# Perceiver cross-attention: scores on two 64-row halves of the array, keys stacked through DRAM, key blocks two at a time

## The chip, the cores and the metric

The kernel runs on one core of one Trainium2 chip. The metric is the device time of one execution in microseconds (us), median of three runs. A core has TensorE (PE: matmuls, with PEld for the loads of their stationary operand), VectorE (DVE), ScalarE (ACT), GpSimd (POOL) and SyncE (SP), which here only issues transfers.

## The reference, cut to what matters

```python
# x: (32, 64, 128) queries; ctx: (32, 1601, 96) keys and values; 16 heads of width 8
q = x_normed @ Wq + bq            # per batch 64 x 128
k = ctx @ Wk + bk                 # per batch 1601 x 128
v = ctx @ Wv                      # bv is added after the attention
s = einsum("bqhd,bkhd->bhqk", q, k) / sqrt(8)
a = softmax(s) @ v                # per batch and head
x = x + a @ Wo + bo               # then a gated linear attention, an FFN and a slot router on 2048 tokens
```

32 batches go through the cross-attention. What follows it works on 2048 tokens of width 128 and is not touched by the change.

## The kernel before, in words

All of it is one program with the order of every engine written by hand. After a short opening (projection of the first batch's keys, a norm, the queries) comes a loop over 16 pairs of batches (`pe_body`, `act_batch`, `dve_body`, one turn of the loop being batches 2j and 2j+1, called u = 0 and u = 1), and after that the rest of the network.

A batch has 1601 keys, cut into 13 blocks of 128 (`KBL`, the last has 65). For each block:

- `pe_scores` (L433) computes the scores of all 16 heads and 64 queries, 1024 columns. A head has only 8 rows, so queries lie in a block diagonal operand, `q_bd`, and keys in `k_stack`. Both are kept as a high and a low half-precision part. There are four groups g of four heads; 128 rows of contraction are 32 head rows (4 heads x 8) times four products of a key part with a query part; the moving operand has 4 heads x 64 queries = 256 columns. Four matmuls of 256 columns per block, into two of four PSUM banks (`par` alternates).
- `act_batch` (L470) takes one exponential over the 128 x 1024 scores into `p_sb`, of which there are two.
- `pe_pv` (L403) multiplies by the values: 8 matmuls in float32 of 128 columns, on four 32-column groups of the array, accumulated in bank 4 + u. The profile counts each float32 matmul as two instructions.

The values operand has a column of ones, so the sum of the softmax comes with it. `pe_gather` (L378) and `dve_gather` gather a pair's result once per pair.

The keys and values of the next batch are made in the same loop, in eight "turns" per batch (`TURNS`, `pe_next`): four chunks of 512 keys (`pe_keys` L330) and four groups of four blocks of values (`pe_values` L338), into banks 6 and 7 in alternation. VectorE empties them: `dve_keys` writes the high and the low part (L347, L349) to `k_parts`, `dve_values` (L370) to `v_sb`. SP then waits for the last key chunk and issues 16 copies within SBUF (`stack_keys`, L360), each of 32 rows, from `k_parts` to `k_stack[1 - u]`. PE waits for them (`k_stacked`) at the next batch's block 0. SP also loads the context (L689). POOL builds `q_bd` from `q_stack` once a batch (L384).

On PE the order inside a block is: scores of block i+1, the turn if there is one, a gather if there is one, values product of block i. Scores of block n wait for the exponential of block n-2 (`exp_done`); the values product of block n waits for its own exponential.

Of the kernel before, what the change touches and what calls it, by code (L numbers as in the profile page):

```python
# [20 lines left out]
P = 128  # L21
# [18 lines left out]
NSTACK = 16  # L40
# [13 lines left out]
def pack():  # L54
# [3 lines left out]
             ("head_mask", P, H), ("row_mask", P, 4), ("bias_a", P, 4)]  # L58
# [26 lines left out]
def perceiver(nc, x_t, ctx_t, w_a, w_b, out_t):  # L85
    with ExitStack() as stack:
# [55 lines left out]
        q_bd = [halves(H * NQ).rearrange("p (g h q) -> p g h q", g=4, h=4) for _ in range(2)]  # L142
        p_start = used[0]
        p_sb = [carve(H * NQ) for _ in range(2)]
        o_sb = carve(4 * P)
        fast_end = used[0]
        q_parts = halves(2 * TOK).rearrange("p (a t) -> p a t", a=2)

        used[0] = p_start
        first_squares = carve(TOK)  # L150
        used[0] = k_stack0
# [18 lines left out]


# [153 lines left out]
        def turn(b, i):  # L325
            return UNITS * b + 8 + i
# [5 lines left out]
        def pe_values(u, g, bank, half=None):  # L332

            blocks = list(range(4 * g, min(4 * g + 4, NB)))
            for i in blocks if half is None else blocks[2 * half:2 * half + 2]:
                k0, n = KBL[i]
                o = (i - 4 * g) * P
                mm = PE.matmul(ps[0:n, bank, o:o + P], ctx_sb[u][:, k0:k0 + n], w("x_wv"), start=True, stop=True)  # L338
            return mm

        def dve_keys(dve, c, bank, stacked, high):
# [3 lines left out]
            if stacked is not None and c == 0:  # L345
                dve.wait_ge(s["k_stacked"], stacked)
# [16 lines left out]
        def stack_queries(queue, g):  # L363
            for c in range(4):
                queue.dma_start(q_stack[32 * c:32 * c + 32, g, :], q_parts[32 * g:32 * g + 32, c // 2, :])\
                    .then_inc(s["q_stacked"], 16)
# [15 lines left out]
        def q_blocks(b, u):  # L382

            return G.tensor_tensor(q_bd[u], q_stack[:, :, bass.ds(b * NQ, NQ)].unsqueeze(2).broadcast_to([P, 4, 4, NQ]),  # L384
                                   w("row_mask").unsqueeze(1).unsqueeze(3).broadcast_to([P, 4, 4, NQ]), ALU.mult)
# [6 lines left out]
        def pe_pv(pe, j, u, i):  # L392
            b = 2 * j + u
            n, par, rows = NB * b + i, (NB * u + i) % 2, KBL[i][1]
            pe.wait_ge(s["exp_done"], n + 3)
            if i == 0:
                pe.wait_ge(s["turn_out"], turn(b, 0) + 2)
# [3 lines left out]
            for h in range(PAIRS):  # L401
                c, r = h % 4, h // 4
                mm = PE.matmul(ps[32 * c:32 * c + 32, 4 + u, r * P:(r + 1) * P], v_sb[u][0:rows, i, h, :],  # L403
                               p_sb[par][0:rows, h * P:(h + 1) * P], start=(i == 0 and r == 0),
# [5 lines left out]
        def pe_next(pe, j, u, t, half):  # L410

            b = 2 * j + u
            if t == 0:
                pe.wait_ge(ctx_in[1 - u], 16 * (j + 1 + u))
            if half != 1:
                pe.wait_ge(s["turn_out"], turn(b, t) + 1)
            if t < 4:
                mm = pe_keys(1 - u, t, 6 + t % 2)
            else:
                mm = pe_values(1 - u, t - 4, 6 + t % 2, half)  # L420
            if half != 0:
                mm.then_inc(s["turn_ps"], 1)

        def pe_scores(pe, b, u, i):

            n, par = NB * b + i, (NB * u + i) % 2
            if i == 0:
                pe.wait_ge(s["q_ready"], b + 1)
                pe.wait_ge(s["k_stacked"], 16 * NSTACK * (b + 1))
# [14 lines left out]
        def pe_body(pe, j, first=False, last=False):  # L444

            for u in range(2):
                b = 2 * j + u
                final = last and u == 1
                for i in range(NB):
                    if i < NB - 1:  # L450
                        pe_scores(pe, b, u, i + 1)
                    elif not final:
                        pe_scores(pe, b + 1, 1 - u, 0)
                    for t, half in TURNS.get(i, ()):
                        if not final:
                            pe_next(pe, j, u, t, half)
                    if u == 0 and i in GATHERS and not first:
                        pe_gather(pe, j - 1, GATHERS.index(i))
                    pe_pv(pe, j, u, i)
# [4 lines left out]
        def act_batch(act, j, u):  # L464
            b = 2 * j + u
            for i in range(NB):
# [3 lines left out]
                A.activation(p_sb[par][0:rows, :].rearrange("p (a n) -> p a n", a=2),  # L470
# [15 lines left out]

        def dve_body(dve, j, first=False, last=False):
            for u in range(2):
                b = 2 * j + u
                for i in range(UNITS):  # L490
                    if last and u == 1:
                        break
                    dve.wait_ge(s["turn_ps"], turn(b, i) + 1)
                    if i < 4:
                        dve_keys(dve, i, 6 + i % 2, 16 * NSTACK * (b + 1), 4 * (b + 1) + i + 1)
                    else:
# [850 lines left out]
```

## Time and profile before

| | |
|---|---|
| median of 3 runs | 1058.42 us (1055.46 to 1058.47) |
| profiled execution, first to last instruction | span 1053.3 us |
| TensorE busy | 953.0 us, 90% of the span |
| ScalarE busy | 536.2 us, 51% |
| VectorE busy | 484.8 us, 46% |
| loop over the 16 pairs | from 45.98 us to 725.57 us |
| mean granted TensorE clock | 0.959 |

The profiled execution's own time isn't among the three runs; the first to the last of its instructions took 1053.3 us, and a launch has some microseconds around that span. The median of the runs is 5.1 us above it. A matmul's duration in the profile contains its way through the array, so the distance between the starts of matmuls, not their duration, is what one costs.

### The profile page before, as it was taken

Reading aid. Unit: us, or ns where it says so; the run is one execution under the profiler, and the core shown is the slowest. Engines: PE = TensorE matmul, PEld = TensorE weight load, DVE = VectorE, ACT = ScalarE, POOL = GpSimd, SP = SyncE. Lnnn points to the kernel's source line nnn. Section 1 sums busy time; section 2 is a strip of 40 time slices with the busy share of each in tenths; the row PEclk is TensorE's granted clock in tenths of the full one; section 3 lists DMA queues with packets and bytes.
Section 4 is the critical chain, followed back from the end, with each engine's and each line's share of the span. In section 5 each row is a group of like instructions: output and inputs, shape, how many; then the busy total and the mean of one; then the engine's idle time right before and its main releaser. Section 6 shows DMA issues by size and latency. Waiting matters only on the chain.

```text
span 1053.3 us, 26216 instructions
## 1 busy us (share of the span) xinstructions
PE 953.0 (90%) x10766; PEld 624.1 (59%) x10766; DVE 484.8 (46%) x788; ACT 536.2 (51%) x571; POOL 119.2 (11%) x70
## 2 busy tenths in 40 slices
PE   7499999999999999999999999997966667995977
PEld 4267766776667767776677667764622225455465
DVE  4333434334434344334433443431759966344754
ACT  1256666666666666666666656665340021232433
POOL 1100001000100010001000100000015642001000
PEclk9799999999999999999999999998987899997989
DMA  5744443454344433544344434420020000000001
GB/s 162 243 109 118 106 121 86 104 122 114 88 104 110 118 96 93 121 109 105 93 111 115 109 86 118 111 68 3 1 60 0 0 1 0 1 1 1 0 1 40
DMA packets 30546, 82.98 MB, mean 79 GB/s; under 512 B 9264, under 2 KB 9264, under 8 KB 30256
## 3 DMA queue, kind: packets, MB, share of 16 engines
q1 hardware_dynamic: 30128, 81.44, 31.0%
q10 hardware_dynamic: 384, 1.05, 0.4%
q8 instruction: 25, 0.41, 0.2%
q14 instruction: 9, 0.07, 0.0%
HBM read 25.27 MB, written 1.05 MB: 25 GB/s over the span
## 4 chain that ended last, share of the span: by engine, by line
PE 80%; DVE 10%; issue 6%; POOL 1%; SPq 1%; DMA 1%; ACT 1%; DVEq 0%; POOLq 0%
PE PS L403 22%; PE PS L433 21%; PE PS L330 9%; PE PS L338 9%; PE PS L222 3%; PE PS L378 3%; PE PS L608 2%; DVE arena L1117 2%; PE PS L230 2%; PE PS L209 2%; DVE arena L1109 1%; PE PS L816 1%; PE PS L822 1%; PE PS L818 1%; SPq L360 1%
## 5 line engine op out<-in xcount | busy, mean ns | idle before, releaser
L470 ACT ACTIVATE arena<-PS 128x1024 f32<-128x1024 f32 (+1 forms) x416 | 424.3, 1024 | 240.9 <-PE PS L433 237.0
L433 PE MATMUL PS<-arena 128*128 128x256 f16 (+1 forms) x1664 | 258.8, 278 | 13.9 <-issue 13.5
L403 PE MATMUL PS<-arena 128*32 128x128 f32 x6656 | 268.4, 278 | 0.5 <-ACT arena L470 0.5
L403 PEld LDWEIGHTS PS<-arena 128*32 128x32 f32 x6656 | 156.9, 109 | 98.9 <-issue 45.5
L370 DVE COPY arena<-PS 128x512 f32<-128x512 f32 (+1 forms) x128 | 75.5, 591 | 291.8 <-PE PS L338 291.8
L433 PEld LDWEIGHTS PS<-arena 128*128 128x128 f16 (+1 forms) x1664 | 132.4, 100 | 106.1 <-issue 93.5
L384 POOL TENSOR_TENSOR arena<-arena,WA 128x1024 f16<-128x1024 f32 x32 | 60.6, 1896 | 623.3 <-PE PS L403 585.1
L338 PE MATMUL PS<-WA,arena 96*128 96x128 f32 (+1 forms) x832 | 128.4, 274 | 1.6 <-DVE QT L1044 1.6
L330 PE MATMUL PS<-arena,WA 96*128 96x512 f32 (+1 forms) x256 | 109.7, 533 | 6.4 <-DMA arena<-ctx_t 6.4
L338 PEld LDWEIGHTS PS<-WA,arena 96*128 96x128 f32 (+1 forms) x832 | 108.8, 187 | 5.3 <-DVE QT L1044 2.5
L347 DVE TENSOR_SCALAR arena<-PS,WA 128x512 f16<-128x512 f32 (+1 forms) x128 | 80.5, 629 | 50.8 <-PE PS L330 35.9
L349 DVE SCALAR_TENSOR_TENSOR arena<-PS,WA,arena 128x512 f16<-128x512 f32 (+1 forms) x128 | 81.4, 636 | 4.5
L330 PEld LDWEIGHTS PS<-arena,WA 96*128 96x128 f32 x256 | 43.0, 198 | 27.9 <-issue 23.5
L608 PE MATMUL PS<-arena,WB 128*128 128x512 f32 x96 | 42.9, 597 | 2.0 <-DVE arena L1126 1.4
L968 ACT COPY arena<-PS 128x512 f32<-128x512 f32 x4 | 2.2, 587 | 81.9 <-PE PS L633 81.9
L501 DVE COPY arena<-PS 128x256 f32<-128x256 f32 x32 | 13.6, 425 | 60.4 <-PE PS L403 58.5
L1117 DVE TENSOR_TENSOR_SCAN arena<-arena 128x2048 f32<-128x2048 f32 x8 | 39.3, 4909 | 0.3
L222 PE MATMUL PS<-stat,back 128*128 128x128 f32 x224 | 28.2, 289 | 10.9 <-DVE stat L262 5.5
L633 PE MATMUL PS<-arena,WB 128*128 128x512 f32 x32 | 22.4, 822 | 15.8 <-DVE arena L598 14.5
L222 PEld LDWEIGHTS PS<-stat,back 128*128 128x128 f32 x224 | 27.1, 202 | 12.3 <-DVE stat L262 6.4
L633 PE MATMUL PS<-AT,WB 128*128 128x512 f32 x32 | 22.2, 822 | 13.3 <-DVE AT L598 12.8
L378 PE MATMUL PS<-arena,WB 128*128 128x128 f32 x256 | 33.7, 275 | 0.5 <-DVE arena L501 0.5
(182 smaller groups left out, 699.3 us busy)
## 6 DMA issues: line engine op xcount, KB each, us to landing
arena<-arena SPq DMA_DIRECT2D x512, 100.1 KB, 2.2
arena<-ctx_t SPq DMA_DIRECT2D x32, 600.4 KB, 4.4
WB<-w_b SPq DMA_DIRECT2D x1, 4106.5 KB, 15.3
arena<-arena SPq DMA_DIRECT2D x20, 128.0 KB, 2.6
X<-x_t SPq DMA_DIRECT2D x1, 1024.0 KB, 7.3
arena<-arena ACTq DMA_DIRECT2D x8, 128.0 KB, 4.9
out_t<-AT SPq DMA_DIRECT2D x4, 256.0 KB, 2.3
WA<-w_a SPq DMA_DIRECT2D x1, 340.0 KB, 3.1
```

The lines of the kernel that those rows point to most:

```text
L222: mm = PE.matmul(ps[:, bank, k * n:(k + 1) * n], matrix[:, at:at + P], stats[:, 0:n], start=True, stop=True)
L330: return PE.matmul(ps[:, bank, 0:n], w("x_wk"), ctx_sb[u][:, k0:k0 + n], start=True, stop=True)
L338: mm = PE.matmul(ps[0:n, bank, o:o + P], ctx_sb[u][:, k0:k0 + n], w("x_wv"), start=True, stop=True)
L347: V.tensor_scalar(hi, ps[:, bank, 0:n], bias("x_bk"), None, ALU.add).then_inc(s["k_high"], 1)
L349: V.scalar_tensor_tensor(lo, ps[:, bank, 0:n], bias("x_bk"), hi, ALU.add, ALU.subtract)\
L370: return V.tensor_copy(v_sb[u][0:rows, 4 * g:4 * g + n, :, 0:16], ps[0:rows, bank, 0:n * P].rearrange("p (n h m) -> p n h m", n=n, h=PAIRS))
L378: mm = PE.matmul(ps[:, bank, at:at + width], w(("sel_num", "sel_den")[k])[:, i * P:(i + 1) * P], o[:, i * width:(i + 1) * width], start=(i ...
L384: return G.tensor_tensor(q_bd[u], q_stack[:, :, bass.ds(b * NQ, NQ)].unsqueeze(2).broadcast_to([P, 4, 4, NQ]), w("row_mask").unsqueeze(1). ...
L403: mm = PE.matmul(ps[32 * c:32 * c + 32, 4 + u, r * P:(r + 1) * P], v_sb[u][0:rows, i, h, :], p_sb[par][0:rows, h * P:(h + 1) * P], start=( ...
L433: mm = PE.matmul(ps[0:rows, 2 * par + g // 2, (g % 2) * 256:(g % 2 + 1) * 256], k_stack[u][:, g, k0:k0 + rows], q_bd[u][:, g, :, :].rearra ...
L470: A.activation(p_sb[par][0:rows, :].rearrange("p (a n) -> p a n", a=2), ps[0:rows, 2 * par:2 * par + 2, :], ACT.Exp).then_inc(s["exp_done" ...
L608: PE.matmul(ps[0:rows, banks + c, :], weight, chunk(src, c), start=True, stop=True)\
```

## The change

1. Scores. The 16 heads are cut into two halves of 8 heads, one in rows 0 to 63 of the array and one in rows 64 to 127 (the columns of Wq and Wk are permuted on the host, `turned`, so that a group g of a half has 2 heads in 16 rows; four products make 64 rows). A block has 8 matmuls of 64 rows and 128 columns instead of 4 of 128 rows and 256 columns. The two halves write to different PSUM banks.
2. Keys through DRAM. `store_keys` writes `k_parts` in 2 transfers to a DRAM tensor; SP waits for them; `stack_keys` reads them back in 4 transfers of 32 rows, each row 12.8 KB, instead of 16 copies within SBUF. The queries go the same way, once: 2 transfers out and 8 in, instead of 16.
3. Order. PE takes two blocks at a time: scores of blocks 2k+2 and 2k+3, one or two turns, a gather, values product of blocks 2k and 2k+1, for k from 0 to 12 over the 26 blocks of a pair. `p_sb` has five buffers. Turns are no longer halved. A batch's turns are now the values of the next batch and the keys of the batch after it; the four key turns of batch 1 move ahead of the loop (`AHEAD` = 12). `q_bd` has half the columns.

```diff
-NSTACK = 16
+K_COPIES = 4
+Q_COPIES = 8
-TURNS = {0: [(0, None), (1, None)], 1: [(2, None)], 2: [(3, None)], 4: [(4, 0)], 5: [(4, 1)], 6: [(5, 0)],
-         7: [(5, 1)], 8: [(6, 0)], 9: [(6, 1)], 10: [(7, None)]}
-GATHERS = (3, 11)
+TURNS = {0: [(0, 0)], 1: [(0, 1)], 2: [(0, 2)], 3: [(0, 3)], 4: [(0, 4)], 5: [(0, 5)], 6: [(0, 6), (0, 7)],
+         7: [(1, 0)], 8: [(1, 1)], 9: [(1, 2)], 10: [(1, 3), (1, 4)], 11: [(1, 5)], 12: [(1, 6), (1, 7)]}
+GATHERS = {3: 0, 5: 1}
+AHEAD = 12
+P_RING = [0, 1, 2, 3] * 4 + [0, 1, 2, 3, 4] * 2
...
+        def store_keys(queue, u):
+            for half in range(2):
+                queue.dma_start(k_turn[u, half].rearrange("a p k -> p a k"), k_parts[64 * half:64 * half + 64, :, :])\
+                    .then_inc(s["k_stored"], 16)
         def stack_keys(queue, u):
-            for g in range(4):
-                for c in range(4):
-                    queue.dma_start(k_stack[u][32 * c:32 * c + 32, g, :], k_parts[32 * g:32 * g + 32, c % 2, :])\
+            for half in range(2):
+                rows = k_turn[u, half].rearrange("a (x g) k -> (a x) (g k)", g=4)
+                for c in range(2):
+                    at = 64 * half + 32 * c
+                    queue.dma_start(k_stack[u][at:at + 32, :, :].rearrange("p g k -> p (g k)"), rows)\
                         .then_inc(s["k_stacked"], 16)
...
         def pe_next(pe, j, u, t):
             b = 2 * j + u
+            if t == 4:
+                pe.wait_ge(ctx_in[u], 16 * (j + 2))
+            pe.wait_ge(s["turn_out"], turn(b, t) + 1)
+            mm = pe_values(1 - u, t, 6 + t % 2) if t < 4 else pe_keys(u, t - 4, 6 + t % 2)
+            mm.then_inc(s["turn_ps"], 1)
...
             for g in range(4):
-                mm = PE.matmul(ps[0:rows, 2 * par + g // 2, (g % 2) * 256:(g % 2 + 1) * 256],
-                               k_stack[u][:, g, k0:k0 + rows],
-                               q_bd[u][:, g, :, :].rearrange("p h q -> p (h q)"), start=True, stop=True)
+                for half in range(2):
+                    part = slice(64 * half, 64 * half + 64)
+                    mm = PE.matmul(ps[0:rows, 2 * par + half, g * P:(g + 1) * P],
+                                   k_stack[u][part, g, k0:k0 + rows],
+                                   q_bd[u][part, g, :, :].rearrange("p e q -> p (e q)"), start=True, stop=True)
...
+            for k in range(NB):
+                for m in (2 * k + 2, 2 * k + 3):
+                    u, i = m // NB % 2, m % NB
+                    if m < 2 * NB:
+                        pe_scores(pe, 2 * j + u, u, i)
+                    elif not last:
+                        pe_scores(pe, 2 * j + 2, 0, i)
+                for u, t in TURNS[k]:
+                    if not last or (u == 0 and t < 4):
+                        pe_next(pe, j, u, t)
+                if k in GATHERS and not first:
+                    pe_gather(pe, j - 1, GATHERS[k])
+                for m in (2 * k, 2 * k + 1):
+                    pe_pv(pe, j, m // NB, m % NB)
...
+            def turn_in(j, last=False):
                 for u in range(2):
+                    b = 2 * j + u
+                    if not (last and u == 1):
+                        sp.wait_ge(s["turn_ps"], turn(b, 3) + 1)
+                        sp.dma_start(ctx_sb[1 - u], ctx_t[bass.ds(b + 3, 1), :, :].rearrange("a c k -> (a c) k"))\
+                            .then_inc(ctx_in[1 - u], 16)
+                    sp.wait_ge(s["turn_out"], turn(b, 7) + 3)
+                    store_keys(nc.sync, u)
+                    sp.wait_ge(s["k_stored"], 32 * (b + 3))
+                    sp.wait_ge(s["score_ps"], NB * (b + 1))
+                    stack_keys(nc.sync, u)
```

Ahead of the loop SP now issues, in this order: `store_keys(0)`, a wait, `stack_keys(0)`, the queries' store, a wait, four of their reads, the load of the weights `WB` (4.1 MB), the context of batch 2, `store_keys(1)`, a wait, `stack_keys(1)`. ACT issues the other four reads of the queries.

## Rows read from the trace of the kernel before

**Rows 1.** Page: span; engine, busy us and share, instructions.

```profile
span 1053.3 us, 26216 instructions
...
PE 953.0 (90%) x10766; PEld 624.1 (59%) x10766; DVE 484.8 (46%) x788; ACT 536.2 (51%) x571; POOL 119.2 (11%) x70
```

**Rows 2.** Page, the chain that ended last: shares of the span.

```profile
PE 80%; DVE 10%; issue 6%; POOL 1%; SPq 1%; DMA 1%; ACT 1%; DVEq 0%; POOLq 0%
```

**Rows 3.** Groups of instructions: busy us, mean ns of one | idle before, releaser.

```profile
L470 ACT ACTIVATE arena<-PS 128x1024 f32<-128x1024 f32 (+1 forms) x416 | 424.3, 1024 | 240.9 <-PE PS L433 237.0
L403 PE MATMUL PS<-arena 128*32 128x128 f32 x6656 | 268.4, 278 | 0.5 <-ACT arena L470 0.5
L433 PE MATMUL PS<-arena 128*128 128x256 f16 (+1 forms) x1664 | 258.8, 278 | 13.9 <-issue 13.5 <-DMA arena<-arena 0.4
...
L470 ACT ACT_TABLE_LOAD x16 | 20.5, 1283 | 7.2 <-issue 6.9
```

**Rows 4.** Timeline of one block with values: start us, us, engine, line.

```profile
316.17 0.65 PE L403 MATMUL PS<-arena 128*32 128x128 f32 x16
...
316.75 0.62 PE L433 MATMUL PS<-arena 128*128 128x256 f16 x4
...
317.20 0.61 PE L338 MATMUL PS<-WA,arena 96*128 96x128 f32 x4
...
317.74 0.65 PE L403 MATMUL PS<-arena 128*32 128x128 f32 x16
```

**Rows 5.** Groups by shape, 50 to 680 us: weight loads of the scores.

```profile
L433 PEld LDWEIGHTS PS<-arena 128*128 128x128 f16 x1420 | 111.3, 99 | 81.3 <-issue 69.9 <-ACT arena L470 2.6
...
L433 PEld LDWEIGHTS PS<-arena 128*65 128x65 f16 x116 | 10.6, 112 | 5.7 <-issue 5.7
```

**Rows 6.** Timeline of ScalarE: two table loads, nine turns of its loop apart.

```profile
304.82 1.28 ACT L470 ACT_TABLE_LOAD   x1
...
687.20 1.28 ACT L470 ACT_TABLE_LOAD   x1
```

**Rows 7.** Timeline of two key chunks: start us, us, engine, line.

```profile
305.90 1.88 PE L330 MATMUL PS<-arena,WA 96*128 96x512 f32 x4
...
307.06 0.75 DVE L347 TENSOR_SCALAR arena<-PS,WA 128x512 f16<-128x512 f32 x1 [1.07 <-PE PS L330]
...
308.51 0.74 DVE L347 TENSOR_SCALAR arena<-PS,WA 128x512 f16<-128x512 f32 x1
```

**Rows 8.** Timeline of the last batch, which has no turns.

```profile
714.06 2.15 ACT L470 ACTIVATE arena<-PS 128x1024 f32<-128x1024 f32 x2 [0.16 <-PE PS L433]
```

**Rows 9.** Page, DMA issues: count, KB each, us from issue to landing.

```profile
arena<-arena SPq DMA_DIRECT2D x512, 100.1 KB, 2.2
arena<-ctx_t SPq DMA_DIRECT2D x32, 600.4 KB, 4.4
...
out_t<-AT SPq DMA_DIRECT2D x4, 256.0 KB, 2.3
```

**Rows 10.** Windows: busy us of engines; granted clock, DMA share, GB/s at the end.

```profile
313.50:322.50 9.00, 9.00 (x140) 6.97 (x135) 1.38 (x2) 5.50 (x6) 0.00 (x0) 1.00 0.68 160
2.00:9.00 7.00, 2.58 (x3) 1.17 (x4) 0.50 (x1) 0.30 (x2) 3.76 (x3) 1.00 1.03 336
1049.00:1052.00 3.00, 0.84 (x2) 0.01 (x1) 1.50 (x2) 0.00 (x0) 0.00 (x0) 1.00 0.86 319
```

**Rows 11.** Timeline ahead of the loop: start us, us, engine, line.

```profile
32.13 5.79 SPq L365 DMA_DIRECT2D arena<-arena  x8
...
45.98 0.37 PE L433 MATMUL PS<-arena 128*128 128x256 f16 x1 [11.85 <-issue]
```

**Rows 12.** Windows there: engines as in rows 10; granted clock, DMA share, GB/s.

```profile
37.00:46.00 9.00, 0.01 (x1) 0.05 (x2) 0.00 (x0) 1.28 (x1) 2.01 (x2) 0.50 1.08 303
46.00:50.00 4.00, 4.00 (x11) 2.19 (x12) 0.34 (x1) 1.94 (x2) 1.74 (x1) 0.50 0.91 394
```

**Rows 13.** Timeline at the end of the loop: the last gather.

```profile
725.57 2.05 PE L378 MATMUL PS<-arena,WB 128*128 128x128 f32 x16 [0.55 <-DVE arena L501]
```

More of the change, by code:

```diff
@@ L330, in pe_keys, with pe_values @@
             return PE.matmul(ps[:, bank, 0:n], w("x_wk"), ctx_sb[u][:, k0:k0 + n], start=True, stop=True)
-        def pe_values(u, g, bank, half=None):
-            blocks = list(range(4 * g, min(4 * g + 4, NB)))
-            for i in blocks if half is None else blocks[2 * half:2 * half + 2]:
+        def pe_values(u, g, bank):
+            for i in range(4 * g, min(4 * g + 4, NB)):
                 k0, n = KBL[i]
@@ L403, in pe_pv @@
                 mm = PE.matmul(ps[32 * c:32 * c + 32, 4 + u, r * P:(r + 1) * P], v_sb[u][0:rows, i, h, :],
-                               p_sb[par][0:rows, h * P:(h + 1) * P], start=(i == 0 and r == 0),
+                               p_sb[buf][0:rows, h * P:(h + 1) * P], start=(i == 0 and r == 0),
                                stop=(i == NB - 1), skip_group_check=True)
@@ L485, in dve_gather, with dve_turn @@
             dve.wait_ge(s["fin_out"], j + 2)
-        def dve_body(dve, j, first=False, last=False):
[L488 to L496, printed above, removed]
-                        dve_values(1 - u, i % 4, 6 + i % 2).then_inc(s["turn_out"], 1)
-                if u == 0 and not first:
-                    dve_gather(dve, j - 1)
-                dve.wait_ge(s["pv_done"], NB * b + NB + 2)
-                V.tensor_copy(o_sb.rearrange("p (i u q) -> p i u q", i=4, u=2)[:, :, u, :],
-                              ps[:, 4 + u, 0:2 * P].rearrange("p (i q) -> p i q", i=4)).then_inc(s["acc_out"], 1)
+        def dve_turn(dve, j, u, t):
+            b = 2 * j + u
+            dve.wait_ge(s["turn_ps"], turn(b, t) + 1)
+            if t < 4:
+                dve_values(1 - u, t, 6 + t % 2).then_inc(s["turn_out"], 1)
+            else:
+                dve_keys(dve, t - 4, 6 + t % 2, 32 * (b + 2), 4 * (b + 2) + t - 3)
+        def dve_body(dve, j, first=False, last=False):
+            for k in range(NB):
+                for u, t in TURNS[k]:
+                    if not last or (u == 0 and t < 4):
+                        dve_turn(dve, j, u, t)
+                if k == max(GATHERS) and not first:
+                    dve_gather(dve, j - 1)
+                if k in (6, NB - 1):
+                    u = k // 7
+                    dve.wait_ge(s["pv_done"], NB * (2 * j + u) + NB + 4)
+                    V.tensor_copy(o_sb.rearrange("p (i u q) -> p i u q", i=4, u=2)[:, :, u, :],
+                                  ps[:, 4 + u, 0:2 * P].rearrange("p (i q) -> p i q", i=4)).then_inc(s["acc_out"], 1)
             if last:
@@ L763, in _ @@
                 pe_values(0, i % 4, 6 + i % 2).then_inc(s["turn_ps"], 1)
+            pe.wait_ge(ctx_in[1], 16)
+            for i in range(8, AHEAD):
+                pe.wait_ge(s["turn_out"], i + 1)
+                pe_keys(1, i - 8, 6 + i % 2).then_inc(s["turn_ps"], 1)
             pe.wait_ge(s["ones_set"], 2)
-            pe_scores(pe, 0, 0, 0)
+            for i in range(2):
+                pe_scores(pe, 0, 0, i)
             pe_body(pe, 0, first=True)
@@ L931, in _ @@
                 A.copy(chunk(q_parts[:, 0, :], c), chunk(QT, c)).then_inc(s["q_high"], 1)
[L932 to L934 removed]
+            act.wait_ge(s["q_stored"], 32)
+            stack_queries(nc.scalar, 1)
             with act.Fori(0, HALF) as j:
@@ L1051, in _ @@
                 dve_values(0, i % 4, 6 + i % 2).then_inc(s["turn_out"], 1)
+            for i in range(8, AHEAD):
+                dve.wait_ge(s["turn_ps"], i + 1)
+                dve_keys(dve, i - 8, 6 + i % 2, 32, i - 3)
             dve.wait_ge(s["first_set"], 3)
```

104 lines of the change are left out of this document (45 added, 59 removed).

## The prediction

> **What bounds the kernel now.** I read the page first, then the chain of waits, then the loop's timeline. The page gives TensorE 90% of the span [rows 1] and the chain that ended last gives it 80% [rows 2]: one engine sets the end. The costliest groups tell where: the loop over the keys. ScalarE's 416 exponentials are busy 424.3 us and idle before them 240.9, 237.0 of it waiting for the scores, while the two matmul groups of the loop wait next to nothing [rows 3]. So PE bounds the loop, and ScalarE is the next bound.
>
> The distances between starts say what PE pays. In a block with values, scores start at 316.75, the value matmuls at 317.20, the values product at 317.74, and the product before began at 316.17 [rows 4]. That is 0.45 for 4 x 256 columns of half precision, so 0.107 per 256 columns and a little; 0.54 for 4 instructions of 128 float32 columns; 0.57 for the product. The product's 16 instructions run on four column groups of the array, so they are four in a row; at 0.107 each, the streams are 0.43, 0.43, 0.43 and what is left, 0.11 ahead of the product and 0.14 behind it, is paid where the array goes from one shape to another. One block is 1.57 us. The table loads stand nine turns apart: (687.20 - 304.82) / 9 = 42.5 us per pair of batches [rows 6]. My sum for a pair: scores 26 x 0.43 = 11.1, products 11.1, values 5.5, keys 5.4 (512 columns cost 2 x 0.43), gather 1.7, changes of shape 26 x 0.25 = 6.5: 41.4, so 1.1 is lost to waits.
>
> **The change, part by part.**
>
> *Scores on two halves.* 8 matmuls of 128 columns. If the halves run side by side a block streams 4 x 0.053 = 0.21 instead of 0.43; if they don't, 8 x 0.053 = 0.43, no gain. These are the two bounds. No row shows two row halves at once, but the product shows four column groups at once, with 32 instructions (loads counted) in 0.43 us, 13 ns each [rows 4]; the scores would have 16 in 0.21, the same rate. Weight loads could stand in the way: 128 columns take 99 ns and 65 columns 112 [rows 5], so the full load isn't the long one. I take 0.21: 26 x 0.22 = -5.6 us per pair.
>
> *Two blocks at a time.* Scores and turn had one shape before (0.45 for 0.43 of stream); now they have two, so a third change of shape arises between them, somewhere from nothing to the dearer 0.14; I take 0.11. Changes fall from 2 per block to 3 per two blocks: 13 x (0.11 + 0.11 + 0.14) = 4.7 instead of 6.5; the bounds are 3.3 and 5.1. The Trainium skill (TensorEngine Tiling (Array Packing), Key Properties) says that changing the tiling mode drains the engine, while tiles of one mode run in parallel; by it the third change is not free, and the trace's 0.11 and 0.14 agree that such changes cost.
>
>  PE's own sum is now 5.6 + 11.1 + 5.5 + 5.4 + 1.7 + 4.7 = 34.0 us per pair. ScalarE needs 26 exponentials at 2.15 / 2 = 1.08 when it is back to back [rows 8] plus a table load of 1.28 [rows 3], 29.3 us: still below PE. Its chain per step is scores, two exponentials, next scores of the second buffer: about 0.44 + 2.15, or 2.6 against a step of 2.5, so it costs little; the table load is late once per pair, 0.7. VectorE needs 1.45 us per key chunk [rows 7] and empties two turns of step 6 in a row: some 0.4. PE-bound pair: 35.1 us. The five probability buffers only let ScalarE go on while two products are queued; they cost nothing. POOL's work halves, and POOL was busy 119.2 us in all [rows 1]. The 16 transfer issues of SP become 6.
>
> *Keys through DRAM.* This is where I expect the path to go. The last key chunk of a batch is now made in step 6 (or 12), and its keys are wanted at step 12 (or at step 5 of the next turn). In between lies, one after the other: emptying, the store to DRAM, SP's wait, the read back. Call store plus read C. Nothing hides it but six steps of PE.
>
> Emptying: in step 6 scores 0.43 + 0.11, a key turn 0.86; VectorE starts 1.16 after the turn [rows 7] and takes 1.45 and for the 65 columns less, say 0.6: 3.9 to 4.1 us after the step began. From step 12 to the second batch's first scores it is 3.9 + C. From those scores to step 6: turn, gather, products and shape changes of step 5, 3.2. So a pair can't be shorter than 3.2 + 4.1 + C + 3.9 + C = 11.3 + 2C (with 0.1 for hops). It is the larger of this and 35.1, so C is hidden up to 11.9 us.
>
> C: the store is 820 KB (128 rows x 2 parts x 3.2 KB), the read 1639 KB. Fixed parts: an output of 256 KB lands after 2.3 us, at 319 / 0.86 = 371 GB/s that is 0.7 moving, 1.6 fixed; the context, 600 KB, lands after 4.4 [rows 9]; at the slower rate below that is 2.5 moving, 1.9 fixed. Rate: the copies within SBUF to 32 rows moved 160 GB/s at a share of 0.68, so 235 at full share; the opening loads to 96 and 128 rows moved 336 at 1.03 [rows 10], so 326. The low end, C at 235 for both: 1.6 + 3.5 + 1.9 + 7.0 + 0.1 = 14.1. The high end at 326: 1.6 + 2.5 + 1.9 + 5.0 + 0.1 = 11.1. The read writes the same 32-row pieces of `k_stack` as the copies, so I take 235 for it; the store has 64 rows and long DRAM rows, between both, 300: 2.7. C = 1.6 + 2.7 + 1.9 + 7.0 + 0.1 = 13.3. Pair: 37.9 us, -4.6 against 42.5.
>
> *Opening.* Before: the copies of the queries are issued from 32.13, first scores at 45.98 [rows 11]. Now: store of 1.05 MB (1.6 + 3.5 at 300), reads of 2.1 MB at 235 (1.5 + 8.9), `q_bd` 1.0 for half the columns: 48.6 to 50, I take 49.3. The keys of batch 1 queue behind the 4.1 MB of weights on SP's queue: 303 GB/s moved in 37 to 46 [rows 12], at up to 400 for the weights alone they end near 58, the context near 60, then C: about 72. The first pair's second batch would want them in step 5, at about 64 (five steps of 2.5, and 2 for a clock still low at first). So first pair: step 6 at 72 + 3.2, step 12 at 72 + 3.2 + 4.1 + 13.3 = 92.7.
>
> *End.* The last pair has no turns but four groups of values. From its start: 3.9 + 13.3 + 0.1 to the keys, then 13 exponentials at 1.08 and a product: 15.1; 32.4 in all.
>
> **Sum.** 92.7 + 14 x 37.9 + 32.4 = 655.7 for the last gather, which began at 725.57 [rows 13]: -69.9. The rest is untouched. 1053.3 - 69.9 = 983.4 of span; the median lies 5.1 above the profile: 988 us.
>
> **The rivals.**
>
> *The DRAM trip is hidden.* C under 11.9, at 326 GB/s or better. For it: contiguous rows of 12.8 KB, and the output's 371 GB/s. Against: 32 rows at 235. Then 35.1 per pair: 68 + 17.5 + 14 x 35.1 + 29.3 = 606, or -119: 939 us.
>
> *The 32-row transfers are capped.* If half of SBUF's partitions is all that a transfer reaches, its rate is at most that of the copies, perhaps 8% under the 235 that I worked out (the 235 is a quotient of a coarse window): 217, C = 1.6 + 3.8 + 1.9 + 7.5 + 0.1 = 14.9, pair 41.1, sum 96.5 + 575.4 + 34.0 = 705.9: -19.7, 1039 us. For it: the 235 of every copy in the loop. Against: reads and stores here have only one side in SBUF. The Trainium skill (SBUF — State Buffer, Door 1: The DMA port swizzle) states that partitions 0 to 63 reach only eight of the sixteen ports, at 27.2 GB/s each: 218 GB/s, an estimate from that page. The trace's 235 lies near it.
>
> *The halves don't run side by side.* PE's sum is 39.6, with waits 40.5; C is then hidden: 95 + 14 x 40.5 + 32 = 694, -31.6: 1027 us.
>
> *Slower.* One mechanism: the trip through DRAM. From C = 15.6 on (pair 42.5) the change loses. A store that waits for DRAM's answer before the read may begin, and a read of what was just written, are in no row. PE then stands still over 3.5 us twice a pair, and standing still cost it the clock ahead of the loop: idle for 11.85 us [rows 11], it was granted 0.50 in 37 to 46 and still 0.50 in 46 to 50, working [rows 12]. At C = 17: pair 45.3, 100 + 634 + 36 = 770, +45: 1103 us.
>
> **How the numbers follow.** Chances: my forecast (C 12 to 14.3) 0.40; hidden 0.22; capped 0.11; no side by side 0.10; slower mechanism 0.17, of which 0.03 ends within 0.3%. A measurement here tells about 0.3%, 3 us, from no change. Of the capped case 0.01 and of the no side by side case 0.01 are given to no change. Faster 0.81, same 0.05, slower 0.14. The range: hidden gives 939, and PE could be some us better than my sum, so 932; up to 1055 it takes in capped and no side by side; left out are most of the slower case and a little below, under 0.2. The likeliest case's own range (C 12 to 14.3) is 945 to 1020.
>
> **What would show it.** The turn of the loop, between table loads: 37.9 us (35.1 hidden, 41.1 capped). PE idle before scores of block 0 with a DMA as releaser, about 1.5 us twice a pair. SP: last key chunk to landing of the fourth read 13.3 us, store 4.3 of it, read 8.9. Scores of two blocks, start of the first to start of the turn: 0.54 us; 0.97 would say that the halves run one after the other. First scores near 49, a stop of some 8 us for the keys of batch 1. The forecast fails if PE waits for something in the loop other than keys, or if the clock falls in it.

## The result, and the profile after

The changed kernel takes 1076.31 us (median of 4 runs, 1074.63 to 1077.85), the kernel before on the same chip 1056.94 us (4 runs, 1054.76 to 1058.47). The ratio is 1.0182 with a 95% interval from 1.0162 to 1.0202: slower by 1.8%. The prediction said 988 us, with a range of 932 to 1055, and gave slower 0.14: the sign was wrong and the time lies outside the range.

From the page of the changed kernel, the lines that answer to [rows 1 to 3] and [rows 9]. L488 is the exponential, L451 the scores (8 matmuls of 64 rows per block), L405 POOL's `q_bd`.

```profile
PE 913.8 (85%) x12430; PEld 635.8 (59%) x12430; DVE 487.6 (45%) x788; ACT 514.7 (48%) x571; POOL 91.9 (9%) x70
...
PE 55%; DMA 19%; DVE 15%; issue 7%; SPq 3%; ACT 1%; DVEq 0%; ACTq 0%
...
L451 PE MATMUL PS<-arena 64*128 64x128 f16 (+1 forms) x3328 | 145.7, 230 | 71.2 <-DMA arena<-k_turn 40.2
...
arena<-k_turn SPq DMA_DIRECT2D x128, 400.2 KB, 6.3
k_turn<-arena SPq DMA_DIRECT2D x64, 400.2 KB, 4.7
```

TensorE is busy 39 us less than before [rows 1], and the kernel is still slower. In the chain its share fell from 80% [rows 2] to 55%, and transfers, 1% before, hold 19%. The scores, which waited for nearly nothing before [rows 3], now stand 71.2 us, 40.2 of it for the read of `k_turn`; of the rest 21.1 are the wait for the queries ahead of the loop.

The waits of the changed kernel: who waited for what, us in total, times, longest.

```profile
PEld PS L451 <- issue: 114.0, 196, 21.2
...
PE PS L451 <- DMA arena<-k_turn: 40.2, 15, 3.4
```

15 waits of 2.7 us on average: PE stops for keys once in a pair of batches, not twice. The loads' "issue" row isn't a second cause: below, the load at 322.04 and the matmul at 322.04 stand for the same keys, and the load is put down to "issue".

One round trip and what PE does meanwhile, from the timeline of the changed kernel: start, us, engine, line, idle before and its releaser.

```profile
306.85 1.23 SPq L365 DMA_DIRECT2D k_turn<-arena  x2
...
308.51 0.64 PE L451 MATMUL PS<-arena 64*128 64x128 f16 x16
...
309.08 1.16 PE L344 MATMUL PS<-WA,arena 96*128 96x128 f32 x8
...
310.17 1.08 PE L424 MATMUL PS<-arena 128*32 128x128 f32 x32
...
311.19 0.64 PE L451 MATMUL PS<-arena 64*128 64x128 f16 x16
...
312.31 1.70 SPq L374 DMA_DIRECT2D arena<-k_turn  x4
...
322.04 0.47 PEld L451 LDWEIGHTS PS<-arena 64*128 64x128 f16 x16 [2.94 <-issue]
322.04 0.64 PE L451 MATMUL PS<-arena 64*128 64x128 f16 x16 [2.67 <-DMA arena<-k_turn]
...
326.20 1.04 PE L451 MATMUL PS<-arena 64*128 64x128 f16 x16
326.20 1.24 SPq L365 DMA_DIRECT2D k_turn<-arena  x2
...
327.17 2.08 PE L344 MATMUL PS<-WA,arena 96*128 96x128 f32 x8
```

The store goes out at 306.85, the read at 312.31, and the scores that want these keys start at 322.04. So C, store plus read, is 5.5 + 9.7 = 15.2 us where 13.3 was predicted; where PE waits for this read in the other turns, the first two left out, it is 15.2 to 15.5. A step of PE is 0.57 (scores of two blocks) + 1.09 (values turn) + 1.02 (two products) = 2.68 us. After the stop the same work takes longer: the turn 2.08 instead of 1.16. The windows around it (us; PE, PEld, DVE, ACT, POOL busy; granted clock; share of the DMA engines; GB/s) show the clock:

```profile
316.00:322.00 6.00, 3.37 (x78) 2.05 (x70) 2.86 (x4) 3.46 (x4) 0.00 (x0) 1.00 0.91 195
322.00:323.00 1.00, 0.96 (x17) 0.77 (x18) 0.00 (x0) 0.51 (x1) 0.00 (x0) 1.00 1.12 269
323.00:327.00 4.00, 4.00 (x52) 2.71 (x50) 2.41 (x5) 1.57 (x3) 0.99 (x1) 0.53 0.01 2
327.00:330.00 3.00, 3.00 (x30) 2.56 (x28) 0.69 (x1) 1.79 (x2) 0.05 (x1) 0.50 0.83 188
```

The granted clock is 1.00 until 323, then 0.53 and 0.50, the lower of the two levels, 1.2 GHz, while PE is busy 7 of 7 us. Only the stop lies ahead of that fall.

The transfers of the same stretch, 306 to 345 us in 40 slices: GB/s moved in each.

```profile
GB/s 0 0 194 181 273 194 0 223 236 210 210 210 210 210 197 217 289 99 0 0 0 0 217 194 282 148 0 210 250 210 197 237 223 197 184 210 269 125 0 0
```

The reads run at about 210 GB/s, and the stores average as much (181 to 282 in their full slices). The load of the next context, issued at 315.04 behind the first of these reads, is in the slices too, but it isn't what makes the read long: the loop's last read of keys that PE waits for has no such load behind it and took 9.9 us (698.45 to 708.32). A turn of the loop is the distance between table loads (same view as [rows 6]), nine turns apart:

```profile
319.06 1.28 ACT L488 ACT_TABLE_LOAD   x1
...
705.31 1.28 ACT L488 ACT_TABLE_LOAD   x1
```

(705.31 - 319.06) / 9 = 42.92 us a pair; before it was 42.49, and 37.9 was predicted. The opening of the changed kernel, to set beside [rows 11], and the last gather, beside [rows 13]:

```profile
38.51 1.70 SPq L386 DMA_DIRECT2D arena<-q_turn  x4
...
59.28 2.04 POOL L405 TENSOR_TENSOR arena<-arena,WA 128x512 f16<-128x512 f32 x2 [53.15 <-DMA arena<-q_turn]
60.43 1.04 PE L451 MATMUL PS<-arena 64*128 64x128 f16 x16 [21.09 <-issue]
...
82.71 0.58 PE L451 MATMUL PS<-arena 64*128 64x128 f16 x7 [4.70 <-issue]
...
744.63 2.05 PE L399 MATMUL PS<-arena,WB 128*128 128x128 f32 x16 [0.55 <-DVE arena L523]
```

First scores at 60.43, 14.4 after those of before; the last gather 19.1 later than before. So 14.4 us of the loss are the opening and 4.6 the 16 pairs: with the median's difference of 19.4 that is the whole result.

### The profile page after: what moved, and what is told of

Read it like the earlier page. It is cut to its first block, busy times and chain, and to the rows that moved or that the text cites. A ratio compares the mean times of both kernels' runs of the same rounds, so it can differ in the third digit from the quotient of the medians.

```text
span 1073.9 us, 29253 instructions
## 1 busy us (share of the span) xinstructions
PE 913.8 (85%) x12430; PEld 635.8 (59%) x12430; DVE 487.6 (45%) x788; ACT 514.7 (48%) x571; POOL 91.9 (9%) x70
## 4 chain that ended last, share of the span: by engine, by line
PE 55%; DMA 19%; DVE 15%; issue 7%; SPq 3%; ACT 1%; DVEq 0%; ACTq 0%
PE PS L424 13%; DMA arena<-k_turn 12%; PE PS L451 8%; PE PS L337 8%; PE PS L344 7%; DMA k_turn<-arena 7%; DVE arena L1162 4%; PE PS L229 3%; DVE arena L1154 3%; PE PS L399 3%; PE PS L630 2%; PE PS L237 2%; PE PS L216 2%; SPq L374 2%; DVE arena L353 2%
## 5 line engine op out<-in xcount | busy, mean ns | idle before, releaser
L488 ACT ACTIVATE arena<-PS 128x1024 f32<-128x1024 f32 (+1 forms) x416 | 402.8, 1021 | 279.2 <-PE PS L451 279.1
L424 PE MATMUL PS<-arena 128*32 128x128 f32 x6656 | 251.8, 296 | 0.4 <-issue 0.4
L424 PEld LDWEIGHTS PS<-arena 128*32 128x32 f32 x6656 | 187.3, 117 | 59.8 <-ACT arena L488 35.9
L451 PE MATMUL PS<-arena 64*128 64x128 f16 (+1 forms) x3328 | 145.7, 230 | 71.2 <-DMA arena<-k_turn 40.2
L451 PEld LDWEIGHTS PS<-arena 64*128 64x128 f16 (+1 forms) x3328 | 105.4, 102 | 120.6 <-issue 114.0
L344 PE MATMUL PS<-WA,arena 96*128 96x128 f32 (+1 forms) x832 | 140.3, 314 | 1.6 <-DVE QT L1086 1.6
L337 PE MATMUL PS<-arena,WA 96*128 96x512 f32 (+1 forms) x256 | 125.2, 599 | 8.2 <-DMA arena<-ctx_t 6.5
L344 PEld LDWEIGHTS PS<-WA,arena 96*128 96x128 f32 (+1 forms) x832 | 113.1, 209 | 17.6 <-issue 4.1
L405 POOL TENSOR_TENSOR arena<-arena,WA 128x512 f16<-128x512 f32 x32 | 33.3, 1042 | 674.5 <-PE PS L424 621.3
L399 PEld LDWEIGHTS PS<-arena,WB 128*128 128x128 f32 x256 | 32.1, 191 | 7.6 <-issue 6.7
L655 PE MATMUL PS<-AT,WB 128*128 128x512 f32 x32 | 21.1, 782 | 13.9 <-DVE AT L620 12.9
```

What stands on the lines that cost most here:

```text
L337: return PE.matmul(ps[:, bank, 0:n], w("x_wk"), ctx_sb[u][:, k0:k0 + n], start=True, stop=True)
L399: mm = PE.matmul(ps[:, bank, at:at + width], w(("sel_num", "sel_den")[k])[:, i * P:(i + 1) * P], o[:, i * width:(i + 1) * width], start=(i ...
L451: mm = PE.matmul(ps[0:rows, 2 * par + half, g * P:(g + 1) * P], k_stack[u][part, g, k0:k0 + rows], q_bd[u][part, g, :, :].rearrange("p e q ...
L488: A.activation(p_sb[P_RING[NB * u + i]][0:rows, :].rearrange("p (a n) -> p a n", a=2), ps[0:rows, 2 * par:2 * par + 2, :], ACT.Exp).then_i ...
```

## The experiments

Edits are against the changed kernel unless said otherwise; ratios are to the kernel before, run on the same chip.

**The loop without the round trip.** How much does the trip cost, and what is PE's own sum? From batch 2 on, keys are neither stored nor read back; the scores take those of batches 0 and 1.

```diff
-                pe.wait_ge(s["k_stacked"], 16 * K_COPIES * (b + 1))
+                if isinstance(b, int) and b < 2:
+                    pe.wait_ge(s["k_stacked"], 16 * K_COPIES * (b + 1))
...
-                    store_keys(nc.sync, u)
-                    sp.wait_ge(s["k_stored"], 32 * (b + 3))
-                    sp.wait_ge(s["score_ps"], NB * (b + 1))
-                    stack_keys(nc.sync, u)
```

> Leaves work out: from batch 2 on the keys are neither stored to DRAM nor read back, and the scores use the keys of batches 0 and 1 again. All else as in the changed kernel. Theory A (the trip through DRAM, 5.4 us of store and 9.6 of read, sets the loop, and the stops that it causes cost clock): a pair of batches falls from 42.9 us to PE's own sum. Its steps in the trace are 2.67 us, so 13 steps and the gather and double turns give about 36.5: -6.4 x 15 = -96 us, near 980. Rival B (the steps of PE with their waits for ScalarE set the loop, the trip only fills what is left): under 1% faster, above 1065.

Measured: 972.3 us, ratio to the kernel before 0.9217 (0.9184 to 0.925). Its page:

```profile
PE 78%; DVE 14%; issue 5%; ACT 1%; DMA 1%; DVEq 0%; SPq 0%; ACTq 0%
```

Two table loads of its timeline, one turn apart:

```profile
319.06 1.28 ACT L489 ACT_TABLE_LOAD   x1
...
355.18 1.28 ACT L489 ACT_TABLE_LOAD   x1
```

A pair is 36.12 us, every turn. The trip costs 6.8 us a pair and, by the ratios (1.0182 - 0.9217), 102 us in all; without it PE is the bound again. My sum for that case was 35.1.

**Rows spread over the partitions.** Is it the blocks of 32, 64 and 16 rows that make the transfers slow? The number of transfers inside the loop and their bytes stay; a read now writes every fourth partition, and a store reads all 128.

```diff
-            for half in range(2):
-                queue.dma_start(k_turn[u, half].rearrange("a p k -> p a k"), k_parts[64 * half:64 * half + 64, :, :])\
+            for a in range(2):
+                queue.dma_start(k_turn[u, a], k_parts[:, a, :]).then_inc(s["k_stored"], 16)
...
-                    at = 64 * half + 32 * c
-                    queue.dma_start(k_stack[u][at:at + 32, :, :].rearrange("p g k -> p (g k)"), rows)\
+            for c in range(4):
+                rows = k_turn[u, c % 2].rearrange("(x g) k -> x (g k)", g=4)
+                queue.dma_start(k_stack[u][c::4, :, :].rearrange("p g k -> p (g k)"), rows)\
...
-        row_mask=mask[:16, :2][np.arange(P) % 16], bias_a=columns(BIAS_A),
+        row_mask=mask[:16, :2][np.arange(P) % 64 // 4], bias_a=columns(BIAS_A),
```

The queries go the same way, in four reads of 32 rows instead of eight of 16.

> Same bytes, same number of reads (4 of 32 rows of 12.8 KB), but the rows of a read lie four apart over all 128 partitions instead of in one block of 32, and the two stores take 128 rows each instead of 64 (the queries likewise, 4 reads of 32 rows for 8 of 16). Theory C (a transfer to or from a block of 32 or 64 partitions is capped near 220 GB/s): read of 1639 KB falls from 9.6 us to about 6.5, store from 5.4 to 4.2; together 10.8, which six steps cover: pair 36.5 to 38, and the opening shortens by some 8 us: near 985. Rival D (the fixed part and DRAM set the trip, whatever the rows): within 1% of 1076.

Measured: 967.02 us, ratio 0.9165 (0.9108 to 0.9222), a tenth under the changed kernel (0.9165 / 1.0182 = 0.900). The reads on its page (KB each, median us from issue to landing), a row of its waits, one trip from its timeline, and GB/s in 40 slices from 312 to 332 us, half a microsecond each (a store goes out at 315.32 there and its read at 319.51):

```profile
arena<-k_turn SPq DMA_DIRECT2D x128, 400.2 KB, 4.8
...
PE PS L446 <- DMA arena<-k_turn: 4.7, 7, 2.7
```

```profile
190.19 0.81 SPq L365 DMA_DIRECT2D k_turn<-arena  x2
...
194.29 2.38 SPq L371 DMA_DIRECT2D arena<-k_turn  x4
...
202.88 0.64 PE L446 MATMUL PS<-arena 64*128 64x128 f16 x16 [0.18 <-DMA arena<-k_turn]
```

```profile
GB/s 0 0 0 0 0 0 0 0 269 391 410 403 167 0 0 0 0 231 179 307 384 359 333 307 231 333 333 295 282 320 269 179 128 38 0 0 0 0 0 0
```

The store takes 4.1 us instead of 5.5 and moves at about 400 GB/s; in the slices of the read, which hold the next context's load as in the changed kernel, 310 GB/s move instead of 210. The landing of a read is seen only where PE waits for it. Here C is 4.1 + 8.6 = 12.7, and in the five other trips of this kind behind the first pair 12.7 to 13.2; where PE didn't wait, it came some 12.5 us behind the store and found the keys. So C lies around 12.5, 2.7 less than in the changed kernel and at the edge of what PE's work hides. The turn is 36.1 to 36.4 us here (311.27, 347.39, 383.50, 419.85), nearly that of the run without a trip. What makes C long is where the rows lie. The Trainium skill (SBUF — State Buffer, Door 1: The DMA port swizzle) says that which of the sixteen ports a partition uses goes by bits of its number, that partitions 32 apart share one, and that partitions 0 to 63 reach only eight ports. By it a block of 32 or 64 rows gets at most 218 GB/s and rows four apart reach all sixteen ports. The trace agrees: 210 lies under that bound, 310 and 400 above it.

**The weights later.** The queries' reads run beside the 4.1 MB of `WB`. Is the late opening theirs, or the weights'?

```diff
-            sp.dma_start(WB[:, :], w_b).then_inc(s["wb_in"], 16)
...
             stack_keys(nc.sync, 1)
+            sp.dma_start(WB[:, :], w_b).then_inc(s["wb_in"], 16)
```

> SP issues the 4.1 MB load of the weights WB after the keys of batch 1 instead of behind the first half of the queries' reads. Theory E (the queries' reads, which took to 59.3 us, share the DMA engines with WB): first scores at about 50 instead of 60.4, and the whole some 8 to 12 us faster, near 1066. Rival F (reads to blocks of 16 partitions are slow by themselves): first scores stay at 57 to 60, no change.

Measured: 1072.76 us, ratio 1.0161 (1.012 to 1.0203): the changed kernel's 1.0182 lies in that interval. First scores at 59.18 instead of 60.43. The window of the queries' reads in this run:

```profile
38.50:57.00 18.50, 2.53 (x5) 1.00 (x4) 3.56 (x7) 1.28 (x1) 0.00 (x0) 0.50 0.99 129
```

129 GB/s at a full share with the weights out of the way, and that is all that moved, a part of the context's load with it. The 2.1 MB of the reads took from 37.82 to 58.04, 104 GB/s for both queues together: the reads of 16 rows are slow by themselves. With spread rows they landed before 44.26 and the first scores came at 45.40.

**Only the order of the work.** Blocks two at a time with five buffers and the new turns, but the scores of before (4 x 256 columns, 128 rows) and the 16 copies within SBUF. Is the gain of PE that of the halves or that of the order, and do the halves run side by side?

```diff
-                for half in range(2):
-                    part = slice(64 * half, 64 * half + 64)
-                    mm = PE.matmul(ps[0:rows, 2 * par + half, g * P:(g + 1) * P],
-                                   k_stack[u][part, g, k0:k0 + rows],
-                                   q_bd[u][part, g, :, :].rearrange("p e q -> p (e q)"), start=True, stop=True)
+                mm = PE.matmul(ps[0:rows, 2 * par + g // 2, (g % 2) * 256:(g % 2 + 1) * 256],
+                               k_stack[u][:, g, k0:k0 + rows],
+                               q_bd[u][:, g, :, :].rearrange("p h q -> p (h q)"), start=True, stop=True)
...
-                    store_keys(nc.sync, u)
-                    sp.wait_ge(s["k_stored"], 32 * (b + 3))
```

> One part alone: two blocks at a time, five probability buffers, the new order of the turns; scores with 128 rows and 256 columns and the 16 copies within SBUF, both as before the change. The copies take 12 us (10 of issue, 2.2 to land), which six steps of 3 us cover, so no trip. A step is 0.89 for the scores of two blocks instead of 0.57. Theory (the halves are worth their stream, 0.32 per step): pair 36.1 + 13 x 0.32 = 40.3 against 42.5 before: near 1030, 2 to 3% faster than before. Rival (the order is what gains, the halves next to nothing): pair below 38, under 1000. Rival (the order gains nothing by itself): 1055 or more.

Measured: 1002.1 us, ratio 0.9502 (0.9474 to 0.9531), better than expected. Its turn is (399.24 - 320.75) / 2 = 39.24. A step of it from the timeline:

```profile
326.95 1.06 PE L434 MATMUL PS<-arena 128*128 128x256 f16 x8
327.85 1.05 PE L344 MATMUL PS<-WA,arena 96*128 96x128 f32 x8
328.84 1.08 PE L409 MATMUL PS<-arena 128*32 128x128 f32 x32
```

Scores of two blocks take 0.90 here and 0.57 on the halves: the halves do run side by side. The turn takes 0.99 here and 1.09 there. 13 x (0.33 - 0.10) = 3.0 us a pair, and the turns differ by 39.24 - 36.12 = 3.1. The order alone is worth 42.49 - 39.24 = 3.25 a pair.

**Matmuls while the keys are awaited.** Does the clock cost something of its own, beside the stop? The first form puts 12 float32 matmuls of 128 columns ahead of the wait.

```diff
+                if not (isinstance(b, int) and b < 2):
+                    pe.wait_ge(s["acc_out"], b + 1)
+                    for _ in range(12):
+                        PE.matmul(ps[:, 4 + u, 0:P], w("x_wk"), w("x_wv"), start=True, stop=True)
                 pe.wait_ge(s["k_stacked"], 16 * K_COPIES * (b + 1))
```

> Ahead of the wait for a batch's keys PE runs 12 float32 matmuls of 128 columns (2.6 us at full clock) on weights, into PSUM columns that are free then; nothing of the result changes. The transfers are as slow as before. Theory A1 (the stop is 2.7 us long, and the granted clock of 0.50 after it costs another 1.5 us per pair): a pair falls from 42.9 to about 41.5, -20 us, near 1056. Rival (the clock after a stop costs nothing, because the transfers set the pair anyway): no change, 1076; if the filler itself gets in the way, slower.

Measured: 1169.56 us, its four runs from 1145.02 to 1180.89, too far apart for a ratio. One row of its waits, the row of its page for transfers of instructions (packets, MB, share of the 16 engines), and one of its stops from its timeline:

```profile
PE PS L455 <- issue: 84.7, 13, 18.0
...
q8 instruction: 91, 1.49, 0.6%
```

```profile
309.95 1.04 PE L455 MATMUL PS<-arena 64*128 64x128 f16 x16 [7.66 <-issue]
```

PE stood 84.7 us on "issue". The longest of these stands, 18.0, lies ahead of the loop, where the changed kernel stood 21.1, and 7.1 lie in the first pair. What is new are seven stops of 7.7 to 8.6 us in the loop. This run tells nothing about the clock. The transfers of instructions grew with the stops: 91 packets, where the kernel before, the changed kernel and all other runs have 25 to 28. So PE seems to have waited for its own code; no run tests this by itself. The second form has 6 matmuls of 256 columns, the same columns in half the instructions:

```diff
+                    for _ in range(6):
+                        PE.matmul(ps[:, 4 + u, 0:2 * P], w("x_wk"), WA[0:CKV, 0:2 * P], start=True, stop=True)
```

> The filler again with half the instructions: 6 float32 matmuls of 256 columns ahead of the wait, 2.6 us at full clock. The first filler added 24 matmul instructions in two places of the loop, and PE then stood 7 us per pair on nothing but its own issue. If that was the number of instructions, this one shows 1 to 2% less than the changed kernel (pair about 41.5, near 1056): theory A1. If PE again stands for several us with issue as the cause, the question of the clock stays open.

Measured: 1069.52 us, ratio 1.0119 (1.008 to 1.0158): its interval ends just under the changed kernel's. Its transfers of instructions, and the place of one former stop from its timeline (L448 is the filler):

```profile
q8 instruction: 28, 0.46, 0.2%
...
322.40 2.86 PE L448 MATMUL PS<-WA 96*128 96x256 f32 x12
325.21 0.64 PE L455 MATMUL PS<-arena 64*128 64x128 f16 x16
...
328.02 0.64 PE L455 MATMUL PS<-arena 64*128 64x128 f16 x16
```

The filler ends where the scores begin, and the next scores follow 2.81 later; after the stop of the changed kernel it was 4.16. The granted clock is 0.946 over the span against 0.892, and from 200 to 600 us 1.00 against 0.90. The turn is (615.49 - 280.14) / 8 = 41.92, one microsecond less, although PE does 5.6 us more work in a pair. The clock's own part is at least 1 us a pair; the filler may hide some more. The loop's stops on "issue" are gone, and so are the added transfers of instructions.

**Only the reads spread.** Spread reads, but stores from 64-row blocks as in the changed kernel: what share has each? The edit, against the run with all rows spread:

```diff
-            for a in range(2):
-                queue.dma_start(k_turn[u, a], k_parts[:, a, :]).then_inc(s["k_stored"], 16)
+            for half in range(2):
+                rows = slice(64 * half, 64 * half + 64)
+                queue.dma_start(k_turn[u, :, rows, :].rearrange("a p k -> p a k"), k_parts[rows, :, :])\
+                    .then_inc(s["k_stored"], 16)
```

> Spread rows for the reads, but the stores from two blocks of 64 rows as in the changed kernel. Theory C (each side of the trip is capped by itself): store 5.3 us, read 6.7, together 12.1, about what six steps cover: pair 36.2 to 37, 1 to 2% above spread_rows, 970 to 985. Rival (the gain was mostly the store's, or comes from the two together): above 1000.

Measured: 1029.55 us, ratio 0.9726 (0.9688 to 0.9763): less of the gain than expected. One trip of it, and the read of one of the last, from its timeline:

```profile
324.18 1.31 SPq L366 DMA_DIRECT2D k_turn<-arena  x2
...
329.68 2.41 SPq L373 DMA_DIRECT2D arena<-k_turn  x4
...
338.19 0.64 PE L448 MATMUL PS<-arena 64*128 64x128 f16 x16 [1.49 <-DMA arena<-k_turn]
...
659.21 2.41 SPq L373 DMA_DIRECT2D arena<-k_turn  x4
...
666.85 0.64 PE L448 MATMUL PS<-arena 64*128 64x128 f16 x16 [0.51 <-DMA arena<-k_turn]
```

The store took 5.5 us, as from 64-row blocks in the changed kernel, so the store's rows count for 1.4 us. The read took 8.5 (the scores start at 338.19), not the 6.7 that was expected, and with all rows spread it took 8.6 to 9.3 where PE waited for it. The last row shows a part of the reason: no context's load lies behind that read, and it took 7.6, so that the load costs a spread read about 1 us. C is 14.0 and the prediction's formula for a pair, 11.3 + 2C, gives 39.3; the turn is (418.56 - 294.65) / 3 = 41.3. C is up to 15.5 in other trips of this run, and the granted clock is 0.93 from 200 to 600 us, where it is 1.00 with all rows spread. How the 2.0 divide between these two isn't told apart.

**All rows spread, the weights last.** The edits of the two runs above together.

> Spread rows and the weights WB after the keys of batch 1. In spread_rows the keys of batch 1 waited behind WB (store issued at 42.8 us, reads only at 58.5). Theory: those reads now start near 47, the first pair loses its stop of about 5 us: 962, 0.5% faster than spread_rows. Rival: PE's first scores or the first context come later instead, no change.

Measured: 963.13 us (four runs, 960.34 to 975.65), ratio 0.9106 (0.908 to 0.9133). First scores at 46.01. The interval overlaps that of spread rows alone: no gain from the weights' place can be told. PE still waits for keys 7 times, 7.6 us in all.

**The store in two pieces.** Rows in blocks as in the changed kernel, but the first 1024 keys go out after the second key turn, so that only the other 577 lie behind the last one.

```diff
+                    sp.wait_ge(s["turn_out"], turn(b, 5) + 3)
+                    store_keys(nc.sync, u, 0, 2 * CH)
                     sp.wait_ge(s["turn_out"], turn(b, 7) + 3)
-                    store_keys(nc.sync, u)
-                    sp.wait_ge(s["k_stored"], 32 * (b + 3))
+                    store_keys(nc.sync, u, 2 * CH, NKV)
+                    sp.wait_ge(s["k_stored"], 64 * b + 128)
```

> Rows in blocks as in the changed kernel, but each batch's store goes out in two pieces: the first 1024 keys after the second key turn, the last 577 after the fourth. Behind the last key chunk are then left 295 KB of store (1.6 fixed, 1.3 moving at the block's 220 GB/s, 2.9 us for 5.4) and the read of 9.6. Theory A (only the length of what follows the last key chunk matters): 12.6 us, just over the 12.3 that six steps cover: pair 36.5 to 37.5, 985 to 1000 us with the slow opening of 60 us kept. Rival (rows in blocks slow other things too, so that shortening the trip isn't enough): above 1030.

Measured: 995.98 us, ratio 0.9452 (0.9433 to 0.9471), 7% under the changed kernel. One row of its waits, and one trip with its stop from the timeline:

```profile
PE PS L451 <- DMA arena<-k_turn: 17.1, 28, 3.1
```

```profile
311.96 5.27 SPq L365 DMA_DIRECT2D k_turn<-arena  x4
319.24 1.71 SPq L374 DMA_DIRECT2D arena<-k_turn  x4
...
328.99 0.64 PE L451 MATMUL PS<-arena 64*128 64x128 f16 x16 [0.47 <-DMA arena<-k_turn]
...
331.80 0.64 PE L451 MATMUL PS<-arena 64*128 64x128 f16 x16
```

The turn is (402.43 - 290.96) / 3 = 37.2. The last piece goes out at 311.96 + 5.27 - 1.24 = 316.0, so C is 329.0 - 316.0 = 13.0, and 11.3 + 2C = 37.3: with a C near the one predicted, the turn is near the one predicted. PE's stops are 0.6 us now (17.1 / 28), and behind this one the next scores follow after 2.81 us, at the full clock, which is 1.00 from 200 to 600 us. So of the changed kernel's 42.92 some 41.7 are its C, and the 1.2 that are left fit the clock's 1 us of the filler's run.

**The three together.** Spread rows, the store in two pieces, the weights last.

> Spread rows, the store in two pieces, the weights WB late. In spread_late PE still stopped 7 times for the keys, 7.6 us in all, and the trip of 11.3 to 12.4 us lay at the edge of what six steps cover. Theory: with 2.5 us of margin no stop is left, pair 36.1 throughout, clock above 0.952: 952 to 960 us, about 0.5 to 1% under spread_late. Rival (more transfers, each with its fixed part, cost what the margin gives): 963 or more.

Measured: 952.07 us, ratio 0.9046 (0.9018 to 0.9073), the fastest of all, under both kernels. The turn is 36.12 us (298.70, 334.82, 370.94), that of the run without any trip, and no wait of PE for keys is left in the loop. First scores at 44.98.

## Why the prediction was wrong

The place was right, and the sizes put on it were not. At the last gather the misses are 744.63 - 655.7 = 88.9 us: 10.7 the first pair's keys (82.71 against 72), 14 x (42.92 - 37.9) = 70.3 the turns, 7.9 in the first pair's second trip and the last pair.

- *C, the step that failed.* I took 13.3 between 11.1 and 14.1; it is 15.2, above the upper bound. That bound had 235 GB/s for everything, the quotient of a window's GB/s and its share of the DMA engines; the same quotient in the changed kernel is 195 / 0.91 = 214. The read moved at 210, which makes 1639 / 210 = 7.8 us instead of 7.0. The store was worse: I gave it 300 "between both", since it has 64 rows; 820 KB in 5.5 - 1.6 = 3.9 us are 210 GB/s. Blocks of 64 rows are no better than blocks of 32; the same bytes with spread rows took 4.1 us. Twice 1.9 is 3.8 of the 5.0 us that a pair is longer.
- *The clock.* Written down for the slower rival only. PE stopped 2.7 us, once a pair, and was then granted 0.50 to 0.53 for 7 us. With C at 15.2 my formula 11.3 + 2C gives 41.7, and 42.92 were measured; where the clock stayed up, the formula fits (37.3 against 37.2 with the store in two pieces) or nearly (41.92 with the filler). So a stop isn't free even when the next limit is a transfer: PE is later at the turn that feeds the next trip (above, 4.16 us from one scores to the next instead of 2.81). That is the other 1.2 of the 5.0. The prediction did name a fall of the clock in the loop as a sign of failing, but its sum has nothing for it.
- *The opening.* 49.3 predicted, 60.43 measured. I put 235 GB/s on reads of 16 rows; 2.1 MB took 20.7 us (38.51 to 59.2), 101 GB/s, and 104 with the weights away. Half the rows, half the rate: the same cause, once more. The Trainium skill (SBUF — State Buffer, Door 1: The DMA port swizzle) gives partitions 0 to 15 four ports and about 109 GB/s, and the 101 lies just under that.
- *PE's sum.* Side by side was right: 0.57 us for the scores of two blocks (0.54 predicted, 0.97 otherwise). The third change of shape costs more than I gave: the values turn takes 1.09 where 0.97 was summed. PE-bound the pair is 36.12 instead of 35.1. In this kernel it cost nothing, since the trip ends later.
- *The form of the pair.* Twice 1.5 us of stop were predicted, one of 2.7 was seen. In the second half of the pair PE came to the next keys at about 341.4, 15.2 behind their store at 326.20, just as they landed: the slow clock had used up that slack.
- *The rivals.* "The 32-row transfers are capped" had C at 14.9, 0.3 from the truth, with a chance of 0.11; from its 1039 us, (42.92 - 41.1) x 14 = 25 and the opening's 11 lead to the measured time. The slower rival was to decide at C = 15.6; opening and clock brought the loss at 15.2 already. "Hidden anyway" needed C under 11.9 by my sum; PE's own pair of 36.12 lifts that limit to 12.4, and the run with spread rows lies at it (about 12.5). What I gave 0.22 for this kernel is nearly what another layout of rows does.

Of the chances, the error was to hold the cap for a rival. The one row of before with transfers to 32 rows gave at most 235 GB/s, and the rule of the ports in the Trainium skill (SBUF — State Buffer, Door 1: The DMA port swizzle) named a reason; against it I had only that reads and stores have one side in SBUF, an argument without a row.

## What to carry to other kernels

Before a round trip through DRAM is priced, look at which partitions each transfer's rows lie on, and lay them over all 128, every fourth one if need be: same bytes, same count, C down from 15.2 to about 12.5. Store early what is ready early, so that only the last piece lies between the last result and the read. Where a stop remains, add the slower clock behind it, and price the opening by the narrowest transfer in it.

## What the runs showed of the hardware

- Rate by rows of a transfer: reads to blocks of 16 rows 101 to 104 GB/s, two queues together; reads to blocks of 32 rows 210; stores from 64 rows 210; reads to rows four apart about 310, the context's load among them; stores from 128 rows about 400. The share of the DMA engines doesn't tell these apart: it was 0.99 at 129 GB/s and 0.91 at 195.
- Two halves of 64 rows halve the time of the scores, less a change of shape: 0.57 us for 16 matmuls of 128 columns against 0.90 for 8 of 256.
- The clock fell to half only after PE was at work again: 1.00 in 322 to 323, 0.53 in 323 to 327. Behind the stop of 0.47 us shown above PE's work went on in its full-speed step of 2.81.
- Twelve short float32 matmuls ahead of each batch's keys (24 instructions) brought seven stops of 7.7 to 8.6 us on "issue" in the loop and 91 packets of instructions for 27; six longer ones with the same columns brought no such stop, and 28 packets.
